# Key and query projections of later batches: two chunks on two halves of the TensorE columns

## What was changed

Batch 0 stays as it is. In batches 1 to 3 `qk` works on two chunks: the weights are 64 columns (keys, queries) in place of 128 (keys, keys, queries, queries), and the first chunk's result goes to partitions 0 to 63 of a bank, the second's to 64 to 127. ScalarE writes four high parts a pair. VectorE makes the low part of each chunk in a step of its own, and copies the queries' high part as well as the keys'. The orders of the entry are new, and `qkp` holds the biases in the new layout, with four more loads and four more small multiplications at the start.

```diff
+            def qk_pair(b, m):
+                pe.wait_ge(c1_done, b * (2 * NB) + (4 * m + 4))
+                bank = acc[bank_of(b, "qk", m)]
+                for h in range(CH):
+                    for i in range(2):
+                        cs = slice((2 * m + i) * IB, (2 * m + i + 1) * IB)
+                        last = mm(bank[i * 2 * D:(i + 1) * 2 * D, :], wqk[:, h, D:3 * D], a[:, h, cs], start=h == 0, stop=h == CH - 1)
+                last.then_inc(qk_rdy, 2)
+            def qk_pair_high(b, m):
+                act.wait_ge(qk_rdy, b * NB + (2 * m + 2))
+                ps = acc[bank_of(b, "qk", m)]
+                for i in range(2):
+                    cs = slice((2 * m + i) * IB, (2 * m + i + 1) * IB)
+                    k, q = slice(2 * i * D, (2 * i + 1) * D), slice((2 * i + 1) * D, (2 * i + 2) * D)
+                    ops.activation(ks[k, cs], ps[k, :], ACT.Identity, bias=qkp[k, :]).then_inc(qk_hi, 1)
+                    ops.activation(qs[D:2 * D, cs], ps[q, :], ACT.Identity, bias=qkp[q, :]).then_inc(qk_hi, 1)
+            def qk_pair_low(b, ck):
...
+                dve.wait_ge(qk_hi, b * (2 * NB) + (2 * ck + 1))
+                ops.tensor_copy(ks[(2 - 2 * i) * D:(3 - 2 * i) * D, cs], ks[k, cs])
+                ops.scalar_tensor_tensor(ks[D:2 * D, cs], ps[k, :], qkp[k, :], ks[k, cs], ALU.add, ALU.subtract)
+                dve.wait_ge(qk_hi, b * (2 * NB) + (2 * ck + 2))
+                ops.tensor_copy(qs[0:D, cs], qs[D:2 * D, cs])
+                ops.scalar_tensor_tensor(qs[2 * D:3 * D, cs], ps[q, :], qkp[D:2 * D, :], qs[D:2 * D, cs], ALU.add,
+                                         ALU.subtract).then_inc(qk_done, 1)
...
-    seq = []
-    for ck in range(NB):
-        m = [("max", u) for u in range(IT * (ck - 2), IT * (ck - 1))] if ck >= 2 else []
-        first, second, middle = [("conv1", 2 * ck)], [("conv1", 2 * ck + 1)], [("qk", ck - 1)] if ck else []
-        seq += first + second + m[:3] + middle + m[3:] if vector else first + m[:2] + middle + m[2:3] + second + m[3:]
-    m = [("max", u) for u in range(EU - 2 * IT, EU)]
...
     if vector:
-        seq += [row, m[0], m[1], one, scale, m[2], qk, v[0], m[3], m[4], m[5], v[1], m[6], v[2], m[7], *v[3:6]]
+        seq = [low[0], low[1], *m[0:4]]
+        for i in (1, 2):
+            at = m[8 * i - 4:8 * i + 4]
+            seq += [*at[0:2], low[2 * i], *at[2:4], low[2 * i + 1], *at[4:8]]
+        at = m[20:]
+        seq += [row, one, *at[0:2], scale, low[6], v[0], *at[2:4], low[7], v[1], *at[4:6], v[2], *at[6:8], v[3], *at[8:10], v[4],
+                *at[10:12], v[5], v[6]]
     else:
-        seq += [v[0], m[0], m[1], row, qk, one, m[2], v[1], m[3], v[2], m[4], m[5], v[3], m[6], v[4], m[7], v[5]]
-    beside = {6: "shift", 8: "shift_rows", 10: "energies", 12: "energies", 14: "energies"}
-    for i in range(6, VU):
+        seq = [*c[0:4], qk[0], c[4], c[5], *m[0:2], c[6], m[2], c[7], m[3]]
+        for i in (1, 2):
+            at, cs = m[8 * i - 4:8 * i + 4], c[4 * i + 4:4 * i + 8]
+            seq += [qk[i], *at[0:2], cs[0], *at[2:4], cs[1], *at[4:6], cs[2], at[6], cs[3], at[7]]
+        at = m[20:]
+        seq += [v[0], qk[3], row, *at[0:2], v[1], one, *at[2:4], v[2], v[3], *at[4:6], v[4], *at[6:8], v[5], *at[8:10], v[6],
+                *at[10:12]]
+    beside = {8: "shift", 10: "shift_rows", 12: "energies", 13: "energies", 15: "energies"}
+    for i in range(7, VU):
```

More of the change, by code:

```diff
@@ L101, in attention_block_kernel @@
         qkb = sb("qkb", [P, 1])
+        qkp = sb("qkp", [P, 1])
         mx = sb("mx", [P, IT, JC])
@@ L284, in load_parameters @@
                     sp.dma_start(qkb[i * D:(i + 1) * D, :], t.unsqueeze(1)).then_inc(par_ld, 16)
+                    n += 1
+                for i, t in enumerate((bk, bq, bk, bq)):
+                    sp.dma_start(qkp[i * D:(i + 1) * D, :], t.unsqueeze(1)).then_inc(par_ld, 16)
                     n += 1
@@ L608, in enter @@
                                 relu_h(b * NB - 1, half)
+                    elif kind == "qk" and not is_first(b):
+                        qk_pair_high(b, i)
                     elif kind == "qk":
@@ L740, in transposed_weights @@
                                       ALU.mult).then_inc(par_ok, 1)
+                for i in range(4):
+                    rows = slice(i * D, (i + 1) * D)
+                    ops.tensor_scalar(qkp[rows, :], qkp[rows, :], even_i[rows, 2 + i % 2:3 + i % 2].bitcast(F32), None,
+                                      ALU.mult).then_inc(par_ok, 1)
                 dve.wait_ge(wt_ok, 1)
@@ L771, in _ @@
             ops.tensor_scalar(par[:, BV, :], par[:, BV, :], gam[:, 0:1], None, ALU.mult).then_inc(par_ok, 1)
-            dve.wait_ge(par_ok, 3)
+            dve.wait_ge(par_ok, 7)
             ops.tensor_tensor(par[:, BV, :], par[:, BV, :], par[:, S2, :], ALU.mult).then_inc(par_ok, 1)
-            dve.wait_ge(par_ok, 4)
+            dve.wait_ge(par_ok, 8)
             ops.tensor_tensor(par[:, B2, :], par[:, B2, :], par[:, BV, :], ALU.add).then_inc(par_ok, 1)
@@ L918, in qk_low @@
                     copy_queries(0)
+            def qk_pair_low(b, ck):
+                m, i = divmod(ck, 2)
+                ps, cs = acc[bank_of(b, "qk", m)], slice(ck * IB, (ck + 1) * IB)
+                k, q = slice(2 * i * D, (2 * i + 1) * D), slice((2 * i + 1) * D, (2 * i + 2) * D)
+                dve.wait_ge(qk_hi, b * (2 * NB) + (2 * ck + 1))
[5 more added lines that the diff above has]
+                                         ALU.subtract).then_inc(qk_done, 1)
+                if ck == 0:
+                    dve.wait_ge(qk_done, b * NB + 1)
+                    copy_queries(0)
             def kept_low(ck):
@@ L938, in enter @@
                             first_down(i // 2 + 2)
+                    elif kind == "low":
+                        qk_pair_low(b, i)
                     elif kind == "qk":
@@ L1245, in bank_read @@
                 kind, i = ring[p - 4]
+                if kind == "qk" and not is_first(b):
+                    i = 2 * i + 1
                 done, per_batch = {"conv1": (c1_done, 2 * NB), "qk": (qk_done, NB),
@@ L1278, in enter @@
                                 out_transposes(b * NB, i)
+                        elif kind == "qk" and not is_first(b):
+                            qk_pair(b, i)
                         elif kind == "qk":
@@ L1427 @@
 FIRST_LOADS = (0, 3, 1, 2, 6, 4)
-N_PAR = 15
-PAR_OPS = 5
+N_PAR = 19
+PAR_OPS = 9
 def _first_sequence(engine):
@@ L1457, in _sequence @@
 def _sequence(vector):
-    seq = []
-    for ck in range(NB):
-        m = [("max", u) for u in range(IT * (ck - 2), IT * (ck - 1))] if ck >= 2 else []
-        first, second, middle = [("conv1", 2 * ck)], [("conv1", 2 * ck + 1)], [("qk", ck - 1)] if ck else []
-        seq += first + second + m[:3] + middle + m[3:] if vector else first + m[:2] + middle + m[2:3] + second + m[3:]
-    m = [("max", u) for u in range(EU - 2 * IT, EU)]
-    v = [("values", i) for i in range(VU)]
-    row, one, scale, qk = ("bound_row", 0), ("bound_all", 0), ("scale", 0), ("qk", NB - 1)
-    if vector:
-        seq += [row, m[0], m[1], one, scale, m[2], qk, v[0], m[3], m[4], m[5], v[1], m[6], v[2], m[7], *v[3:6]]
-    else:
-        seq += [v[0], m[0], m[1], row, qk, one, m[2], v[1], m[3], v[2], m[4], m[5], v[3], m[6], v[4], m[7], v[5]]
-    beside = {6: "shift", 8: "shift_rows", 10: "energies", 12: "energies", 14: "energies"}
-    for i in range(6, VU):
+    c, m, v = ([(kind, i) for i in range(n)] for kind, n in (("conv1", 2 * NB), ("max", EU), ("values", VU)))
+    row, one, scale = ("bound_row", 0), ("bound_all", 0), ("scale", 0)
+    low, qk = [("low", i) for i in range(NB)], [("qk", i) for i in range(NB // 2)]
+    if vector:
+        seq = [low[0], low[1], *m[0:4]]
[5 more added lines that the diff above has]
+                *at[10:12], v[5], v[6]]
+    else:
+        seq = [*c[0:4], qk[0], c[4], c[5], *m[0:2], c[6], m[2], c[7], m[3]]
[7 more added lines that the diff above has]
+    for i in range(7, VU):
         seq.append(v[i])
         if i in beside:
-            seq.append((beside[i], (i - 10) // 2))
+            seq.append((beside[i], {13: 1, 15: 2}.get(i, 0)))
     return seq
@@ L1483 @@
 A_SEQUENCE = [x for x in SEQUENCE if x != ("values", 0)]
-A_SEQUENCE.insert(A_SEQUENCE.index(("qk", NB - 1)) + 1, ("values", 0))
+A_SEQUENCE.insert(A_SEQUENCE.index(("qk", NB // 2 - 1)) + 1, ("values", 0))
 FIRST_SEQUENCE, V_FIRST, A_FIRST = (_first_sequence(e) for e in "PVA")
```

## What the kernel has to compute

```python
out = bilinear_resize(x, 64, 64)
out = relu(bn(conv1x1(out, conv1_w), bn1_s, bn1_b))
q, k, v = conv1x1(out, q_w, q_b), conv1x1(out, k_w, k_b), conv1x1(out, v_w, v_b)   # 32, 32, 256 rows; N = 4096 columns
attn = softmax(einsum('bdi,bdj->bij', q, k), axis=-1)
out = gamma * einsum('bcj,bij->bci', v, attn) + out
out = relu(bn(out, bn2_s, bn2_b))
out = bilinear_resize(bn(conv1x1(out, conv2_w), bn3_s, bn3_b), 128, 128)
return relu(out + x)
```

## The kernel as it stood

| | before |
|---|---|
| time, median of 3 (range) | 2323.15 us (2320.75 to 2323.3) |
| profiled execution: time, span | 2322.82 us, 2321.0 us |
| granted TensorE clock, mean | 0.997 |
| busy: TensorE, VectorE, ScalarE, GpSimd | 97%, 79%, 76%, 74% |
| share of the chain that ended last: TensorE, VectorE, ScalarE | 89%, 2%, 2% |
| of it `conv1`, `qk`, `values` (L1215, L1223, L1231) | 3%, 2%, 4% |

### Its profile

How to read it: one execution, slowest core, us unless ns; L and a number is a source line. 1 busy time by engine, 2 the same in 40 slices (tenths; PEclk the granted TensorE clock), 3 DMA queues, 4 the chain that set the end, 5 groups by cost and what they waited for, 6 DMA issues and landing times.

```text
span 2321.0 us, 48794 instructions
## 1 busy us (share of the span) xinstructions
PE 2258.0 (97%) x16126; PEld 1651.9 (71%) x16126; DVE 1835.2 (79%) x3390; ACT 1760.5 (76%) x3389; POOL 1719.6 (74%) x1610
## 2 busy tenths in 40 slices
PE   5889999999999999999999999999999999999998
PEld 3457777777667777777847777777766777777774
DVE  7686688887678888888667888888867888888888
ACT  5578888887658888888756888888875788888874
POOL 7994469998379999999728999999946454444465
PEclk9999999999999999999999999999999999999999
DMA  6312113322103232233301223323310221122422
GB/s 209 117 55 65 37 55 109 109 103 97 55 28 108 103 109 102 99 108 109 110 1 66 101 108 109 109 100 109 109 55 1 74 71 66 64 73 73 154 91 100
DMA packets 59275, 204.13 MB, mean 88 GB/s; under 512 B 8752, under 2 KB 9840, under 8 KB 59120
## 3 DMA queue, kind: packets, MB, share of 16 engines
q1 hardware_dynamic: 41696, 138.93, 18.4%
q10 hardware_dynamic: 17424, 63.45, 6.8%
HBM read 135.24 MB, written 67.11 MB: 87 GB/s over the span
## 4 chain that ended last, share of the span: by engine, by line
PE 89%; DVE 2%; ACT 2%; issue 1%; DVEq 0%; ACTq 0%
PE acc L1312 19%; PE acc L1314 19%; PE acc L1313 19%; PE et L1178 9%; PE emx L1166 5%; PE acc L1231 4%; PE acc L1215 3%; PE wrk L1166 3%; PE acc L1223 2%; PE wrk L1202 1%; PE wrk L1203 1%; PE wrk L1201 1%; PE wrk L1191 1%; PE et L1144 1%; DVE pl L808 0%
## 5 line engine op out<-in xcount | busy, mean ns | idle before, releaser
L1312 PE MATMUL acc<-vh,ph 128*128 128x257 f16 x4096 | 1120.8, 274 | 1.8 <-DVE vl L931 1.1
L1314 PE MATMUL acc<-vh,pl 128*128 128x257 f16 x4096 | 1116.8, 273 | 0.0
L1313 PE MATMUL acc<-vl,ph 128*128 128x256 f16 x4096 | 1111.5, 271 | 0.0
L493 ACT ACTIVATE ph<-et 128x512 f16<-128x512 f32 x1024 | 611.0, 597 | 276.5 <-PE et L1178 270.2
L808 DVE TENSOR_TENSOR pl<-et,ph 128x512 f16<-128x512 f32 x1024 | 701.3, 685 | 139.9 <-ACT et L494 136.9
L494 ACT ACTIVATE et<-et 128x512 f32<-128x512 f32 x1024 | 606.9, 593 | 0.0
L1313 PEld LDWEIGHTS acc<-vl,ph 128*128 128x128 f16 x4096 | 401.2, 98 | 264.3 <-issue 0.5
L1312 PEld LDWEIGHTS acc<-vh,ph 128*128 128x128 f16 x4096 | 400.9, 98 | 63.6 <-DVE vl L931 2.2
L1314 PEld LDWEIGHTS acc<-vh,pl 128*128 128x128 f16 x4096 | 395.5, 97 | 56.5
L405 POOL TENSOR_TENSOR ct<-cd,uw 128x512 f32<-128x512 f32 x246 | 343.4, 1417 | 90.8 <-DVE xres L902 84.2
L1178 PE MATMUL et<-qs,ks 98*128 (+1 forms) x1024 | 390.1, 381 | 7.9 <-DVE pl L808 7.9
(11 more groups left out here) (190 smaller groups left out, 2832.0 us busy)
## 6 DMA issues: line engine op xcount, KB each, us to landing
xres<-in_x SPq DMA_DIRECT2D x139, 512.0 KB, 4.5
out<-xres ACTq DMA_DIRECT2D x121, 512.0 KB, 2.6
xin<-in_x SPq DMA_DIRECT2D x110, 512.0 KB, 3.7
xr<-in_x SPq DMA_DIRECT2D x7, 512.0 KB, 7.6
out<-xr SPq DMA_DIRECT2D x6, 512.0 KB, 2.7
out<-xr SPq DMA_DIRECT2D x2, 256.0 KB, 2.1
osb<-in_L_conv_conv_w SPq DMA_DIRECT2D x1, 256.0 KB, 7.6
osb<-in_L_conv_v_w SPq DMA_DIRECT2D x1, 256.0 KB, 7.7
```

Source lines behind the costliest of these rows:

```text
L493: ops.activation(ph[:, t % 4, :], et[t % 2][:, :], ACT.Exp)
L1312: mm(acc[it][:, 0:C + 1], ph[:, tt % 4, pt], vh[:, tt, 0:C + 1], start=tt == 0, stop=False)
L1313: mm(acc[it][:, 0:C], ph[:, tt % 4, pt], vl[:, tt, :], start=False, stop=False)
L1314: last = mm(acc[it][:, 0:C + 1], pl[:, tt % 4, pt], vh[:, tt, 0:C + 1], start=False, stop=tt == JT - 1)
```

## On the chip

| | before | after |
|---|---|---|
| time, median of 14 runs | 2323.03 us | 2328.87 us |
| profiled execution: span | 2321.0 us | 2327.0 us |
| busy TensorE | 2258.0 us | 2243.5 us |
| entry of batch 1 / 2 / 3 (first convolution to first matmul of a block) | 80.54 / 82.27 / 80.36 us | 81.13 / 82.51 / 81.41 us |
| of it in batch 1: up to the first `values`, from there on | 46.52, 34.02 us | 43.66, 37.47 us |

The account below looks back on a forecast made before the run. It took TensorE to bound the entries of batches 1 to 3: 15.5 us saved against 5.4 + 4.2 of waits for convolutions, 3 for banks and 0.5 at the start, -15.5 + 13.1 = -2.4, so 2321 us, range 2309 to 2335.

Parts of the forecast that it names:

- The projection itself: Entries of batches 1 to 3: halves at once, a pair takes 2.15 us for 3.44, 15.5 us saved over 12 pairs.
- The waits for ScalarE: Entries: pairs wait for convolutions just ahead; second and third 0.9 us each, 5.4 in all; first 1.4 more each, 4.2.
- its own terms: Second and third pair's wait: 0.85 us of eviction and 0.2 of handover, less 0.22, put at about 0.9.
- VectorE: about 1 us a batch of waits for banks, in the tail: Tail of entries: VectorE, at 7.22 of 8 us, gets four more maxima and a second low step; 3 us lost.
- Four small loads and multiplications at the start: Start of the kernel: the added loads and multiplications cost 0.5 us.
- The strongest way to slower: Entries: float32 passes run one after the other, no 15.5 us, about 11 us of waits stay, 2334 us; slower overall 0.30.

## Afterwards

### Why the prediction was wrong

In the entries of batches 1 to 3, where the keys, queries and values of an image are made, the change runs the key and query projections of two chunks (a pair) on two halves of the columns. The prediction was 2321 us, 2.4 us of gain; measured were 2328.87 us, 5.8 us slower than 2323.03. **The main cause is that TensorE's saving in these entries came back as waits for VectorE and ScalarE, and four small loads delayed the start besides.** A low step below is VectorE's work on the float16 low parts of one chunk, and the tail is the part of an entry from the first `values` on. With VectorE's low steps cut to 32 of 512 columns and the pairs placed one convolution later, no wait of TensorE is left in the entry of batch 1 and it takes 73.83 us: 6.71 less than before (80.54). The changed kernel takes 81.13: the same 6.71 won and 7.30 of waits put on top.

- *The projection itself: if the halves run at once, five steps for eight passes, 1.29 us a pair, 15.5 us in all.* Right in kind and too small: two passes run at once from first to last, a pair takes 1.87 us for 3.44, 1.57 a pair, 12 x 1.57 = 18.8 us. The Trainium skill, TensorEngine Tiling (Array Packing), Key Properties, says that different tiles can execute in parallel; the trace agrees, with starts 6 to 7 ns apart. Four steps of 0.43 us are 1.72, so the change to half arrays and back costs at most 0.15 us a pair.
- *The waits for ScalarE: a pair waits for the convolution just ahead, 0.9 us at the second and third pair (its own terms give 0.83), 2.1 us at the first, 0.68 of which was lost before.* Right: by the starts of the matmuls 0.90, 0.90 and 1.87 us (0.74, 0.74 and 1.71 us, 3.2 us an entry, in the view of waits). But placing the pair one convolution later won only 1.68 us in the entry of batch 1 and brought the time to 2324.24 us, since 2.3 us of waits for VectorE's maxima lay behind them.
- *VectorE: about 1 us a batch of waits for banks, in the tail.* This is the step that failed. VectorE's low steps cost 3.94 us in the entry of batch 1 on their own: with them narrow and nothing else changed, it falls from 81.13 to 77.19 us and the time by 13.2 us, to 2315.72. 2.41 us lie in the tail, where VectorE is busy 7.75 of 8 us, and 1.54 in the part ahead of it, for which the prediction had nothing. The remaining 1.68 of the 7.30 us go only when both kinds of wait are gone (1.68 + 3.94 + 1.68 = 7.30): either one hides a part of the other.
- Why VectorE weighs more: not because it works more. In the entry of batch 1 it is busy 54.78 us, where it was 55.23, and the low steps take 16.5 us of that for 16.0 before. What changed is when this work falls. A pair brings both its low steps together, with eight maxima of 0.6 to 0.7 us between pairs, and the second low step frees the bank that the period's last convolution needs, whose eviction the next pair waits for. I had read VectorE's busy time, and not this ring. The ring is read from the rows; no run has split the two low steps. In the tail the order adds to it: VectorE stands idle for 3.66 us until the first step of a bound of the values, which TensorE computes behind the last pair. With that step ahead of the pair the tail falls from 37.47 to 36.27 us and the time to 2325.19 us.
- *Four small loads and multiplications at the start, 0.5 us.* Too small by a factor of four. The loads are issued 0.46 us apart in the queue that also brings the image, so all that follows is late by 2 us. With the biases made from those already loaded, batch 1 starts at 610.45 us instead of 612.60, and the time is 2326.81 us, 2.1 less.
- *The strongest way to slower: the halves run one after the other.* It didn't happen; the kernel became slower with the full overlap.

The sum over the profiled executions: 2.51 us later at batch 1, +0.59, +0.24 and +1.05 in the three entries, +1.7 in the blocks and the end, 6.1 in all. The +0.24 of batch 2 compares unlike things: before, TensorE's granted clock was 0.58 from 1166.43 to 1170.00 us, a part of it at the lower of its levels (1.2 of 2.4 GHz), after 2.08 us in which TensorE stood idle, and that entry takes 1.73 us longer than batch 1's; after the change the clock was 1.00 there. The blocks' part is not settled. The blocks of batches 1 and 2 took 475.80 and 473.44 us before and 476.51 and 474.58 after. With the biases made from those already loaded and the same order of entry they take 475.86 and 473.81; with the four loads kept and the low steps narrow 475.97 and 473.84. So neither the order nor the loads make the difference by themselves.

The Trainium skill, TensorEngine Tiling (Array Packing), Performance Considerations, warns that "Tiling speeds up TensorE but not PSUM evacuation". The trace agrees for VectorE, whose subtractions from the bank take 0.74 to 0.75 us each as before. ScalarE's work on a pair even fell, from six steps of 0.68 us to four, so the waits for it come from the order and not from its load. A period from pair to pair takes 12.17 us for 12.05, with 1.57 us less of matmul in it.

### What to carry to other kernels

When matmuls that feed other engines are made faster, follow the ring from one such group to the next through evictions, low parts and banks, and price that ring by its rows; the saving counts only as far as TensorE is longer than the ring. Bundling two steps into one saves the engine that bundles, and makes the engines behind it get their work late and in one lump: here VectorE had no more to do in an entry than before, and TensorE came to wait for it. Small loads put into the issue queue at the start cost their issue time each (0.46 us here), for everything behind them; a column that can be made from data already there is cheaper.

### What was not expected of the hardware

- The two column halves run side by side for float32 as well, eight passes in four steps of 0.43 to 0.48 us (1.87 us a pair instead of 3.44), and for either order of issue. With all passes of the first half issued ahead, the starts still come in twos, 13 to 14 ns apart. The records don't name the half; if passes of one half follow each other 0.43 us apart, as full-width ones do, one of every two is the second half's, and across halves the starts don't keep to the program's order.
- A load of 32 single values holds the issuing queue for 0.46 us (0.42 us of issue), as long as one of 512 KB of the image takes to be issued (0.43 us): four of them moved what follows in the queue by 2 us.
